# 1/std spread by TensorE, gate rows straight from transposes, and an order in which a strip's experts straddle two steps

### What is the reference?

```python
def _L0_conv_ref(x, ...):                 # windows of 8 x 8 tokens, 4 heads of 16
    qkv = xh @ w_qkv.T
    ...
    attn = jnp.einsum('whnd,whmd->whnm', q, k) * scale + bias[None]
    attn = jax.nn.softmax(attn, axis=-1)
    out = jnp.einsum('whnm,whmd->whnd', attn, v)
    ...
    out = out @ w_proj.T + b_proj
...
def _L0_ffn_ref(x, ...):                  # 8 experts, 2 of them per token
    router_probs = jax.nn.softmax(x @ router_w + router_b, axis=-1)
    top_p, top_i = jax.lax.top_k(router_probs, K)
    top_p = top_p / jnp.sum(top_p, axis=-1, keepdims=True)
    expert_out = jnp.einsum('bnd,edc->bnec', x, expert_w) + expert_b
    gathered = jnp.take_along_axis(expert_out, top_i[..., None], axis=2)
    return jnp.einsum('bnk,bnkc->bnc', top_p, gathered)
...
x = x + _L0_conv_ref(_ln_c(x), ...)       # x: (4, 64, 128, 128); _ln_c: over the 64 channels
t = _to_tokens(x)
t = t + _L0_ffn_ref(_ln_t(t), ...)
```

### Which lines change?

1/std stays on the chip: ScalarE and VectorE split it into a high and a low part, and TensorE spreads both over the partitions with a selection matrix into the two PRE banks, from which VectorE scales x. The gates are laid out so that four transposes give the rows for the bias product directly; only the broadcast rows still go through memory. The calls of every engine are put in another order: experts 0 to 5 of a strip are multiplied in one step, experts 6 and 7 in the next, the statistics of a strip move one step later, the router one step earlier, and strip loads are issued after the gate rows.

```diff
-            def write_std(s):
-                sp.wait_ge(rstd_done, s.count(1, 1))
-                for a in range(2):
-                    sp.dma_start(std_dram[s.buf(2), a].rearrange("(c t) -> c t", c=4),
-                                 var[16 + a:P:32, :]).then_inc(std_written, 16)
-            def spread_std(s):
-                sp.wait_ge(std_written, s.count(32, 32))
-                wait(sp, xr_ready, s.count(1, 0))
-                for a in range(2):
-                    sp.dma_start(rstd[64 * a:64 * a + 64, :], std_dram[s.buf(2), a].partition_broadcast(64)
-                                 ).then_inc(rstd_loaded, 16)
...
-            def load_gate_rows(s):
-                for row, part in ((0, 1), (32, 2), (64, 1)):
-                    for x in range(2):
-                        sp.dma_start(grow[s.buf(2)][row + E * x:row + E * x + E, :, :].bitcast(F32),
-                                     gates_dram[s.buf(4), part].rearrange("(a e) (x t) -> x e a t", a=2, x=2)[x]
-                                     ).then_inc(grow_loaded, 16)
...
@@ sync, one step
                 if s[5].on:
-                    spread_gates(s[5], 2)
                     spread_gates(s[5], 3)
                 if s[6].on:
                     store(s[6])
-                if s[0].on:
-                    load(s[0])
-                if s[5].on:
-                    load_gate_rows(s[5])
-                if s[1].on:
-                    write_std(s[1])
-                    spread_std(s[1])
                 if s[4].on:
                     swap_tokens(s[4])
                     write_gates(s[4])
                     spread_gates(s[4], 0)
                     spread_gates(s[4], 1)
+                    spread_gates(s[4], 2)
+                if s[0].on:
+                    load(s[0])
...
+            def spread_std(st, s):
+                pe.wait_ge(low_ready, s.count(1, 1))
+                if s.c == 0:
+                    pe.wait_ge(sel_ready, 1)
+                free(st, "spread", 0)
+                free(st, "spread", 1)
+                for c in range(4):
+                    last = mm(two_banks(PRE)[:, c * QT:(c + 1) * QT], sel[:, c, :], rstd_hl[:, :], start=True, stop=True,
+                              skip_group_check=True)
+                last.then_inc(spread_full, 1)
...
             def transpose_gates(st, s):
-                pe.wait_ge(gp_ready, s.count(2, 2))
+                pe.wait_ge(gp_ready, s.count(4, 4))
                 free(st, "gT", 0)
-                nc.tensor.transpose(bank[:, PRE, 0:P], gp_rs[:, :], cv("ident"))
-                for part in range(2):
-                    last = nc.tensor.transpose(bank[:, PRE, P + P * part:2 * P + P * part],
-                                               gp_hl[:, part, :].bitcast(F32), cv("ident"))
+                for ttl in range(4):
+                    last = nc.tensor.transpose(bank[:, PRE, 128 * ttl:128 * ttl + 128],
+                                               gp[:, ttl, :, :, :].rearrange("p k x m -> p (k x m)").bitcast(F32),
+                                               cv("ident"))
                 last.then_inc(gt_full, 1)
...
-                    last = mm(bank[:, Y_BANK + a, :], eb[:, :], grow[s.buf(2)][:, a, :], start=False, stop=True,
+                    last = mm(bank[:, Y_BANK + a, :], eb[0:96, a, :], gt[s.buf(2)][0:96, :], start=False, stop=False,
...
+            def signed_std(s):                          # ScalarE
+                if s.c == 0:
+                    act.wait_ge(sel_ready, 1)
+                act.wait_ge(rstd_done, s.count(1, 1))
+                wait(act, low_ready, s.count(1, 0))
+                af(signed[:, :], var[:, :], ACT.Identity, scale=low_sign[:, 0:1]).then_inc(signed_ready, 1)
...
+            def split_std(s):                           # VectorE
+                dve.wait_ge(signed_ready, s.count(1, 1))
+                wait(dve, spread_full, s.count(1, 0))
+                nc.vector.scalar_tensor_tensor(out=rstd_hl[:, :], in0=var[:, :], scalar=is_low[:, 0:1],
+                                               in1=signed[:, :].bitcast(F32), op0=ALU.mult, op1=ALU.add
+                                               ).then_inc(low_ready, 1)
...
         ROUNDS = {
-            0: [("lgT", 4, L_ready, 2), ("K", 2, k_ready, 2), ("Q", 2, q_ready, 1), ("stats", 0, var_done, 1),
-                ("gT", 4, gsb_ready, 1), ("proj", 3, prj_ready, 1), ("V", 2, v_ready, 2)],
+            0: [("lgT", 4, L_ready, 2), ("K", 2, k_ready, 2), ("Q", 2, q_ready, 1), ("stats", 1, var_done, 1),
+                ("gT", 4, gsb_ready, 2), ("V", 2, v_ready, 2), ("proj", 3, prj_ready, 1), ("spread", 1, xr_ready, 1)],
```

More of the change, by code:

```diff
@@ L82, in build_program @@
         var = sb("var", [P, QT])
-        rstd = sb("rstd", [P, LT])
+        signed = sb("signed", [P, QT], F32R)
+        rstd_hl = sb("rstd_hl", [P, QT], F32R)
         xr = [sb(f"xr{b}", [P, 2, CW, N]) for b in range(2)]
@@ L126, in build_program @@
         gsum = sb("gsum", [P, 16, E])
[L128 to L132, removed]
+        gp = sb("gp", [P, 4, 4, 2, 2 * E], F32R)
+        gt = [sb(f"gt{b}", [P, CH], F32R) for b in range(2)]
+        gt_rs = [sb(f"gt_rs{b}", [P, CH]) for b in range(2)]
         gz = sb("gz", [P, GZ_RING, 2, LT])
         ob = [sb(f"ob{b}", [P, LT]) for b in range(2)]
-        gates_dram = nc.dram_tensor("gates_dram", [4, 3, 2 * E, LT], F32, kind="Internal").ap()
-        std_dram = nc.dram_tensor("std_dram", [2, 2, LT], F32, kind="Internal").ap()
+        gates_dram = nc.dram_tensor("gates_dram", [4, 2 * E, LT], F32, kind="Internal").ap()
         bank = ctx.enter_context(nc.psum_tensor("bank", [P, 8, 512], F32))
@@ L348, in late_loads @@
                 sp.dma_start(rel_int, rel.rearrange("k q -> (k q)").partition_broadcast(P)).then_inc(rel_loaded, 16)
-                for dst, src in ((wproj[:, :], proj), (rbias[:, :], router_bias), (ebraw, expert_bias)):
+                for dst, src in ((wproj[:, :], proj), (rbias[:, :], router_bias)):
                     sp.dma_start(dst, src).then_inc(late_loaded, 16)
+                sp.wait_ge(sel_set, 1)
+                for row in range(0, 3 * 32, E):
+                    a, x = row // E % 2, row // (2 * E) % 2
+                    sp.dma_start(ebraw[row:row + E, a, C * x:C * x + C], expert_bias[E * a:E * a + E, C * a:C * a + C]
+                                 ).then_inc(late_loaded, 16)
+                sp.wait_ge(sel_made, 1)
+                sp.dma_start(sel_low[2:P, :], sel_high[0:P - 2, :]).then_inc(sel_moved, 16)
             @stepped
@@ L595, in _ @@
                 s = st.strips()
+                if s[3].on:
+                    transposes(s[3], 3)
+                if s[4].on:
+                    transpose_logits(st, s[4])
+                if s[6].on:
+                    experts(s[6], 6)
+                if s[2].on:
+                    keys(st, s[2])
                 if s[6].on:
@@ L599, in _ @@
                 if s[3].on:
[L600 to L606, removed]
-                    denominators(s[3], 0)
[L608 to L623, removed]
+                    transposes(s[3], 4)
+                    denominators(s[3], 0)
                 if s[2].on:
@@ L626, in _ @@
                 if s[5].on:
-                    experts(s[5], 3)
+                    experts(s[5], 0)
+                    experts(s[5], 1)
+                if s[2].on:
+                    scores_left(s[2], 0)
                 if s[3].on:
@@ L630, in _ @@
                 if s[2].on:
-                    scores_left(s[2], 0)
+                    scores_right(s[2], 0)
+                if s[3].on:
+                    values(s[3], 2)
+                    values(s[3], 3)
+                if s[1].on:
+                    channel_sums(st, s[1])
                 if s[3].on:
                     denominators(s[3], 1)
-                if s[2].on:
-                    scores_right(s[2], 0)
-                if s[3].on:
                     transposes(s[3], 6)
                 if s[5].on:
-                    experts(s[5], 4)
-                if s[0].on:
-                    channel_sums(st, s[0])
+                    experts(s[5], 2)
                 if s[3].on:
@@ L653, in _ @@
                 if s[2].on:
[L654 to L658, removed]
+                    value_rows(st, s[2])
                 if s[3].on:
@@ L663, in _ @@
                 if s[2].on:
-                    transposes(s[2], 1)
                     scores_left(s[2], 2)
+                    transposes(s[2], 0)
+                    scores_right(s[2], 2)
+                if s[5].on:
+                    experts(s[5], 3)
                 if s[3].on:
@@ L668, in _ @@
                 if s[2].on:
-                    scores_right(s[2], 2)
+                    transposes(s[2], 1)
                 if s[5].on:
-                    experts(s[5], 6)
+                    experts(s[5], 4)
+                    experts(s[5], 5)
+                if s[1].on:
+                    spread_std(st, s[1])
```

(118 more changed lines are left out.)

133 lines of the change are left out of this document (68 added, 65 removed).

### What does the profiler show before the change?

The page is one execution under the profiler, slowest core; times in us unless marked ns, Lnnn a source line. Parts: engine busy times, 40 slices in busy tenths (PEclk is TensorE's granted clock), DMA queues, the critical chain, the costliest instruction groups (busy, mean ns, idle before and its releaser), DMA issues.

```text
span 1262.0 us, 38803 instructions
## 1 busy us (share of the span) xinstructions
PE 1095.4 (87%) x16678; PEld 570.0 (45%) x16678; DVE 883.5 (70%) x1398; ACT 698.2 (55%) x1153; POOL 438.5 (35%) x359
## 2 busy tenths in 40 slices
PE   4787989998989998999999998999899898998754
PEld 3444444444545444444444444544444454444311
DVE  3345787777778777776677777787778876677552
ACT  1376556656666565656655666665566655654410
POOL 1002333234344333243433324433433334433443
PEclk7599899999999899999988999999999999999877
DMA  5115678888777678787767878777778887765777
GB/s 166 35 41 121 157 181 197 198 197 187 186 191 192 170 190 204 182 210 163 181 170 178 205 192 201 176 193 170 183 181 208 201 193 170 176 161 136 173 181 171
DMA packets 71017, 219.77 MB, mean 174 GB/s; under 512 B 13632, under 2 KB 26560, under 8 KB 54336
## 3 DMA queue, kind: packets, MB, share of 16 engines
q1 hardware_dynamic: 70848, 217.30, 71.9%
HBM read 177.15 MB, written 23.33 MB: 159 GB/s over the span
## 4 chain that ended last, share of the span: by engine, by line
DMA 39%; PE 30%; issue 12%; SPq 6%; POOL 6%; DVE 3%; ACT 3%; POOLq 0%; ACTq 0%
DMA xs<-in_x 18%; DMA gz<-gates_dram 17%; PE bank L588 6%; PE bank L471 5%; PE bank L504 4%; SPq L343 3%; PE bank L459 3%; SPq L323 3%; DMA gates_dram<-gsb 3%; POOL gz L896 3%; PE bank L486 2%; PE bank L521 2%; PE bank L528 2%; DVE ob L1017 2%; PE bank L538 2%
## 5 line engine op out<-in xcount | busy, mean ns | idle before, releaser
L896 POOL TENSOR_TENSOR gz<-gz,tt 128x1024 f32<-128x1024 f32 x96 | 242.8, 2529 | 327.6 <-DMA gz<-gates_dram 327.6
L588 PE MATMUL bank<-gz,wex 64*64 64x512 f32 x2048 | 294.4, 652 | 19.2 <-DVE gz L1009 9.9
L1009 DVE TENSOR_TENSOR gz<-gz,tt 128x1024 f32<-128x1024 f32 x160 | 224.2, 1403 | 110.2 <-DMA gz<-gates_dram 110.1
L987 DVE TENSOR_REDUCE mx<-bank 128x16 f32<-128x1024 f32 x128 | 156.2, 1220 | 81.3 <-PE bank L471 81.3
L471 PE MATMUL bank<-km,qs 32*64 32x128 f32 x4096 | 178.3, 287 | 7.4 <-issue 7.1
L504 PE MATMUL bank<-cst,probs 128*128 128x128 f32 x1024 | 171.9, 292 | 9.5 <-ACT pt L738 3.9
L504 PEld LDWEIGHTS bank<-cst,probs 128*128 128x128 f32 x1024 | 113.2, 144 | 134.1 <-issue 108.1
L738 ACT ACTIVATE pt<-bank 128x512 f32<-128x512 f32 x256 | 151.4, 591 | 24.5 <-PE bank L504 22.2
L471 PEld LDWEIGHTS bank<-km,qs 32*64 32x64 f32 x4096 | 113.3, 135 | 105.9 <-issue 89.0
L869 POOL TENSOR_TENSOR tt<-prj,xs 128x512 f32<-128x512 f32 x64 | 80.8, 1285 | 225.5 <-ACT prj L755 225.5
L994 DVE TENSOR_TENSOR probs<-bank,mx 128x1024 f32<-128x1024 f32 x128 | 156.0, 1219 | 2.2
(11 more groups left out here) (97 smaller groups left out, 1357.5 us busy)
## 6 DMA issues: line engine op xcount, KB each, us to landing
gz<-gates_dram SPq DMA_DIRECT2D x256, 512.0 KB, 12.0
xs<-in_x SPq DMA_DIRECT2D x32, 512.0 KB, 14.3
rstd<-std_dram SPq DMA_DIRECT2D x64, 256.0 KB, 4.0
tx<-tt SPq DMA_DIRECT2D x128, 128.0 KB, 3.9
out<-ob SPq DMA_DIRECT2D x128, 128.0 KB, 13.1
gates_dram<-gsb SPq DMA_DIRECT2D x32, 192.0 KB, 2.1
grow<-gates_dram SPq DMA_DIRECT2D x192, 32.0 KB
gz<-in_rel SPq DMA_DIRECT2D x1, 2048.0 KB, 9.4
```

What stands on the lines that cost most here:

```text
L588: last = mm(bank[64 * x:64 * x + 64, Y_BANK + a, :], wex[64 * a:64 * a + 64, e, :], gz[64 * a:64 * a + 64, s.pair(e)[1], e % 2, x * CH:(x ...
L896: tt_(gz[:, k, e % 2, :], gz[:, k, e % 2, :], tt[s.buf(4)][:, :], op=ALU.mult).then_inc(z_pool, 1)
L987: red(mx[g % 2][:, :], two_banks(S_BANK).rearrange("p (c k) -> p c k", k=N), axis=AX_X, op=ALU.max).then_inc(max_done, 1)
L1009: tt_(gz[:, k, e % 2, :], gz[:, k, e % 2, :], tt[s.buf(4)][:, :], op=ALU.mult).then_inc(z_dve, 1)
```

### How long did it take before?

| what | before |
|---|---|
| median of 3 runs | 1263.94 us |
| the profiled execution's own time | 1263.9 us |
| its span in the profile | 1262.0 us |
| TensorE busy (matmuls) | 1095.4 us, 87% |
| VectorE busy | 883.5 us, 70% |
| ScalarE busy | 698.2 us, 55% |
| GpSimd busy | 438.5 us, 35% |
| data moved | 219.77 MB, mean 174 GB/s |
| chain that ended last | DMA 39%, PE 30%, issue 12% |

### What was expected?

The prediction took TensorE to bound the steady state, but not tightly. With 1.6 us off each of 32 steps, 51 us, and nothing given back in the ramp, it forecast 1212 us, range 1172 to 1256 us.

### Faster or slower?

Faster: a run takes 3.9% less time than it did.

The changed kernel takes 1214.93 us (median of 4 runs, 1211.91 to 1216.16), the kernel before 1264.07 us in the same comparison; the ratio is 0.9614, 95% interval 0.9574 to 0.9654. The profiled execution took 1211.9 us, its span is 1210.1 us. One of the 4 runs of the new parts in the old order (1338.57 us) was slow at a lower clock and is left out of its ratio.

A forecast was written before the change was run, and what follows sets the result against it.

The forecast's parts named there:

- The stall at the turn of a step: Where one step turns into the next, VectorE's waits for gate rows, 3.5 us a step, leave TensorE without an expert.
- Less traffic and a free sync queue: DMA and sync queue: about 23 MB of 220 MB vanish, and the 123.5 us wait for the std write.
- What the new parts cost: Per step: about 0.7 us of TensorE, on the path; 1 us ScalarE, 0.4 us VectorE, 1 us GpSimd, off it.
- The sum: Whole kernel: 1.6 us off each of 32 steps, 51 us, with nothing given back at the start, makes about 1212 us.
- give nothing back in the ramp: Start of the kernel: the small setup transfers added there were to cost none of the 51 us gain.
- The other side: Two PRE banks: a serial chain of nine uses adds 1 us a step, about 1285 us; slower by over 0.5% given 0.12.

### Why the prediction came out right, and which of its steps missed

**Main cause.** The kernel before was held by two loops through memory, one turn a step: the gates' write, their broadcasts, the products and the next gates (34.4 to 38.4 us), and the load of x over its squares to the next load (35.0 us). The changed kernel has neither on the chain of work that ended last: DMA falls from 39% to 3% of it, the step from 35.46 to 33.34 us. Neither half of the change does this alone. The new order with 1/std and the bias rows still sent through memory took 1259.6 us, 0.3% less than before, with an interval up to no difference. 1/std and the bias rows kept on the chip, in the old order, took 1325.4 us, 4.8% more. Together they take 1214.9 us, 3.9% less. That the x loop held is shown by opening it: with x loaded a step ahead the kernel before took 1243.9 us, 1.5% less, and the gate rows' share of its chain rose from 17% to 33%. That the gate loop held is read from the chains of three kernels (the one before, the one with x ahead, and the old order with the new parts); it wasn't opened by itself, so this half of the cause is argued and not shown.

**The stall at the turn of a step goes: so it was, but not for the reason given.** The prediction expected VectorE's waits for gate rows, 38.0 us from 500 to 900 us, to go, and they are gone there; the clock stays at 1.00 where it was 0.95 from 600 to 800 us. Two things in its picture were not so. It called the kernel before bound by TensorE and took the waits for a matter of when rows are requested; they were the visible end of a loop that ran over the products, the top two and the write, and transfers had 39% of the chain, TensorE 30%. It also had TensorE stand without an expert to multiply. In the stall read at 669 us TensorE stood 1.89 us in front of its key products, whose PSUM bank held the router's results until VectorE, behind its late gate product, had moved them.

**Less traffic and a free sync queue: the size is right, the role wasn't.** 27.3 MB are saved, where 23 were forecast. With the old transfers put back unused the changed kernel took 1240.9 us, so they are worth about 23 us in the new order (1.9%; 16 to 31 us by the interval of that run). In the old order the same saving brought no gain that showed: there the gate loop held the kernel, and its turns grew from 36.1 to 37.9 us on average (from 200 to 1200 us). The sync queue's wait of 123.5 us for the write of 1/std was said to hold the gate writes back. It did not: from 500 to 900 us the queue waited after it, in each of the eleven steps, for the gates themselves to be ready (39.8 us).

**What the new parts cost.** The four matmuls of the spread and one more transpose were taken at 0.7 us of TensorE a step; the four matmuls alone came to 0.74 us. At full clock a step's TensorE work was taken as near 32 us, with 0.7 us added and 1.3 us of gaps, 34 us; it measured 31.9 us with the additions in it and 1.4 us of gaps. The prediction did not see what the new parts give VectorE: with one operand in PSUM its scaling of x takes 1208 ns, and in the new order with both in SBUF beside GpSimd it took 2189 ns on average. VectorE was busy for 993 us there and 904 us in the changed kernel, which has more to do. How many microseconds of the time this is was not isolated: of the 3.5% between these two kernels the transfers are 1.9%, and the rest is open.

**The sum: two terms off, in opposite directions.** The step was to give 1.6 us in each of 32, 51 us; it gave 2.12 us in each of 31, 66 us. The start was to give nothing back; it gave back 14.0 us. 66 less 14 is the 51.9 us of the spans, beside the 51 of the forecast, so the nearness of 1212 to 1214.9 us is in part luck. The missed step is "give nothing back in the ramp, where small setup transfers are added". The setup is the small part of it: building the selection matrix behind the one-hot tables brought the first output from 170.9 to 167.7 us and the kernel to 1208.4 us. The new order without any of the new setup has its first output at 172.0 us, against 156.9 us before. In it a strip's statistics stand one step later, so the first strip's variance is worked out at 29.8 instead of 15.3 us, behind the tables of the setup; that accounts for 6.7 us up to the first scaling of x, and where the other 8.4 us arise wasn't followed.

**The other side.** A serial chain over the two shared PSUM banks was to cost 1 us a step and bring the time to 1285 us; 32 steps of 1 us on 1264 us would be 1296 us. It did not show: TensorE's only large wait in the changed kernel is for VectorE's normalised rows, 13.6 us in 400. The changed kernel is sensitive elsewhere, in a way that the prediction did not name: moving two products on VectorE ahead of the top two, with no work added, made 1344.3 us.

### What carries over to other kernels?

Before pricing a change to a pipelined kernel, follow the chain of waits around one whole step and write down each loop that closes in it, with its length. Here opening one of two loops of nearly the same length gave 1.5% of the time, and parts that added to the other made the kernel 4.8% slower although they saved 27 MB. An order and the transfers it was made for belong together, so test them in both combinations before crediting either. Price the start by itself: it gave back 14 of 66 us here.

### What did the runs show of the hardware?

- VectorE's operations with all inputs in SBUF can take twice as long or more beside GpSimd's. In the new order with 1/std in SBUF, the scaling of x, 1215 ns at its shortest, took 2287 ns in the median beside GpSimd's residual and products, and the guard of the variance, a one-input operation of 128 x 256, took between 282 and 2392 ns. VectorE's operations of 128 x 1024 with an input in PSUM kept their length, on average 1208 to 1224 ns in the kernels before and after and in the new order with 1/std in SBUF. The Trainium skill, "GPSIMD Engine Reference", section "Specifications", says that GpSimd's SBUF interfaces are shared with VectorE and that VectorE instructions with two SBUF inputs or in a two-port mode contend; the rows of the scaling agree. Whether the guard ran in such a mode the trace doesn't show.
- A small write to memory is not cheap by being small. For 64 KB of gates the sync queue waited 2.6 us a step until they had landed (longest 2.6), for 192 KB in the kernel before 2.05 us (longest 3.3): the one with a third of the data took longer on average. The Trainium skill, "DMA: Bandwidth & Descriptors", section "Anatomy of one DMA", puts a fixed cost of about 2 us, most of it the receipt of the write, on a transfer that GpSimd issues. These are issued by the sync engine; their waits are of that size.
- A short stall of TensorE was followed by a stretch at half clock. In the kernel before it stood idle for 1.89 us until 670.8 us; the granted clock was 1.00 until 669 us, 0.50 (the lower of its two levels, 1.2 GHz) from 670 to 676 us while TensorE was busy again, and 1.00 (2.4 GHz) from 677 us. The 24 matmuls in that stretch took 5.6 us; 24 of the same two lines at full clock take 3.1 us (8 in 1.02 us). In the changed kernel, whose TensorE is busy for 96% of the time, the clock is 1.00 from 200 to 1100 us.
